# The last of 138 pair stores issued in nine parts of 96, 7, 6, 5, 4, 3, 2, 1 and 4 rows

**Profiler page.** The page is one execution under the profiler, slowest core; times in us unless marked ns, Lnnn a source line. Parts: engine busy times, 40 slices in busy tenths (PEclk is TensorE's granted clock), DMA queues, the critical chain, the costliest instruction groups (busy, mean ns, idle before and its releaser), DMA issues.

```text
span 282.4 us, 3105 instructions; the slowest of 8 cores (275.9 to 282.4 us)
## 1 busy us (share of the span) xinstructions
PE 213.5 (76%) x828; PEld 151.0 (53%) x828; DVE 169.0 (60%) x138; ACT 46.4 (16%) x87; POOL 91.3 (32%) x90
## 2 busy tenths in 40 slices
PE   0096900000599999999999999999999999999930
PEld 0075800000488766666676766666766667666720
DVE  0044300000677787877887878778877878778870
ACT  3143200000031214112113111211121111111000
POOL 0399330000046354623426522342252222232100
PEclk9997975555589999999999999999999999999995
DMA  7999999999999999999999999998999999998993
GB/s 194 294 339 332 330 330 350 303 324 357 387 341 342 350 350 349 352 347 344 350 348 346 343 346 338 344 339 337 343 339 346 336 346 343 350 345 323 365 371 126
DMA packets 25791, 94.17 MB, mean 333 GB/s; under 512 B 2864, under 2 KB 2864, under 8 KB 25776
## 3 DMA queue, kind: packets, MB, share of 16 engines
q1 hardware_dynamic: 25776, 93.99, 95.5%
HBM read 21.63 MB, written 72.35 MB: 333 GB/s over the span
## 4 chain that ended last, share of the span: by engine, by line
DMA 44%; PE 27%; SPq 17%; DVE 7%; issue 2%; DVEq 0%
DMA out<-stage 44%; PE products L190 27%; SPq L119 11%; SPq L122 7%; DVE stage L206 7%; DVEq L205 0%; DVEq L201 0%; SPq L127 0%; DVEq L204 0%
## 5 line engine op out<-in xcount | busy, mean ns | idle before, releaser
L206 DVE TENSOR_TENSOR stage<-products,x_sb 128x1024 f32<-128x1024 f32 x138 | 169.0, 1225 | 105.9 <-DMA out<-stage 66.3
L190 PE MATMUL products<-left_hi,w_lo 128*128 128x512 f32 x276 | 96.2, 430 | 57.2 <-DVE stage L206 39.4
L167 POOL TENSOR_TENSOR w_lo<-w_sb,w_hi 128x256 fp32r<-128x256 f32 x69 | 51.1, 741 | 163.1 <-ACT w_hi L149 163.0
L190 PEld LDWEIGHTS products<-left_hi,w_lo 128*128 128x128 f32 x276 | 44.5, 193 | 94.5 <-issue 91.6
L190 PE MATMUL products<-left_lo,w_hi 128*128 128x512 f32 x276 | 88.0, 400 | 0.0
L190 PE MATMUL products<-left_hi,w_hi 128*128 128x512 f32 x276 | 87.7, 399 | 0.0
L149 ACT ACTIVATE w_hi<-w_sb 128x256 fp32r<-128x256 f32 x69 | 28.8, 418 | 210.0 <-PE products L190 203.7
L190 PEld LDWEIGHTS products<-left_lo,w_hi 128*128 128x128 f32 x276 | 53.2, 193 | 12.5
L190 PEld LDWEIGHTS products<-left_hi,w_hi 128*128 128x128 f32 x276 | 53.2, 193 | 12.4
L162 POOL TENSOR_TENSOR left_lo<-x_sb,left_hi 128x1024 fp32r<-128x1024 f32 x17 | 40.6, 2392 | 8.4 <-ACT left_hi L140 8.4
L140 ACT ACTIVATE left_hi<-x_sb 128x1024 fp32r<-128x1024 f32 x17 | 17.6, 1047 | 1.5 <-DMA x_sb<-x 1.4
## 6 DMA issues: line engine op xcount, KB each, us to landing
out<-stage SPq DMA_DIRECT2D x138, 512.0 KB, 9.4
x_sb<-x SPq DMA_DIRECT2D x24, 512.0 KB, 17.7
w_sb<-w SPq DMA_DIRECT2D x16, 512.0 KB, 19.5
w_sb<-w SPq DMA_DIRECT2D x1, 640.0 KB, 20.2
```

Of the source, the lines that this page charges most:

```text
L167: nc.gpsimd.tensor_tensor(w_lo[:, k % SPLIT_RING, :], w_sb[:, at], w_hi[:, k % SPLIT_RING, :].bitcast(F32), AluOpType.subtract).then_inc(w ...
L190: done = nc.tensor.matmul(products[:, p % product_ring, cut], stationary, moving[:, s % LEFT_RING, cut], start=m == 0, stop=m == len(passe ...
L206: nc.vector.tensor_tensor(stage[:, p % STAGE_RING, :], products[:, p % product_ring, :], x_sb[:, j, :], AluOpType.mult).then_inc(multiplie ...
```

**Starting point.**

- time, median of 2 runs: 284.28 us (283.98 to 284.58)
- the profiled execution's own time: 283.89 us
- its span, slowest core (core 6): 282.4 us
- spans of cores 0, 2, 4, 6: 281.9, 281.1, 282.3, 282.4 us
- spans of cores 1, 3, 5, 7: 276.0, 276.9, 275.9, 276.3 us
- PE, VectorE, GpSimd, ScalarE busy: 76%, 60%, 32%, 16% of the span
- DMA moved: 94.17 MB, mean 333 GB/s
- chain that ended last: DMA 44%, PE 27%, SyncE's queue 17%, VectorE 7%

**Task.**

```python
# r_x: (4096, 24, 128) f32, L0_rec_W: (276, 128, 128) f32
pairs = np.array(list(itertools.combinations(range(F), 2)))
pi, pj = pairs[:, 0], pairs[:, 1]
xi, xj = x[:, pi, :], x[:, pj, :]
p = jnp.einsum('bpe,pef->bpf', xi, W) * xj
```

**Change tried.** The stores of the first 137 pairs stay as they are. The last pair's 128 rows go out in nine stores one after the other, of 96, 7, 6, 5, 4, 3, 2, 1 and 4 rows, each with a semaphore of its own. The 96 rows are spread over all 16 DMA engines, 6 on each. A store of n rows with n under 16 lies on the first n engines, one row on each. SyncE waits at the end for the seven buffers' earlier stores and then for the nine parts.

```diff
+LAST_CUTS = (96, 7, 6, 5, 4, 3, 2, 1, 4)
...
+        last_stored = [sem(f"last_stored{k}") for k in range(len(LAST_CUTS))]
...
-            for p in range(n_pairs):
+            for p in range(n_pairs - 1):
 
                 sp.wait_ge(multiplied, p + 1)
                 sp.dma_start(out[p], stage[:, p % STAGE_RING, :]).then_inc(stored[p % STAGE_RING], 16)
 
+            last, at = n_pairs - 1, 0
+            sp.wait_ge(multiplied, n_pairs)
+            for k, n in enumerate(LAST_CUTS):
+                sp.dma_start(out[last, at:at + n], stage[at:at + n, last % STAGE_RING, :]
+                             ).then_inc(last_stored[k], 16)
+                at += n
+
             for r in range(STAGE_RING):
-                sp.wait_ge(stored[r], 16 * len(range(r, n_pairs, STAGE_RING)))
+                sp.wait_ge(stored[r], 16 * len(range(r, n_pairs - 1, STAGE_RING)))
+            for k in range(len(LAST_CUTS)):
+                sp.wait_ge(last_stored[k], 16)
```

**Estimate beforehand.** The prediction took DMA engines draining the last stores to bound the end. A 0.3 us gain from two rows fewer, against 0.1 to 0.3 us of completion writes and waits, summed to about -0.1 us: 284.2 us, range 283.3 to 285.3.

**Effect.** Run time stayed within half a per cent, up by 0.26%.

The kernel after the change takes 284.63 us (median of 23 runs, 283.83 to 285.63), the one before 283.99 us (22 runs, 283.39 to 284.6). The ratio is 1.0026, with a 95% interval of 1.0017 to 1.0034. That is slower by about 0.7 us, small, but clear of the noise. 284.2 us was forecast.

What follows compares the result with a forecast made beforehand.

Steps and rivals of the forecast that it cites:

- The view of the end: After 277.3 us some two of sixteen DMA engines drain stores alone for 3.6 us, to about 281, at 0.16 us a row.
- a lag of 22 rows: At the end of the kernel each of two late engines is about 22 rows behind the rest; 2 rows can't repair it.
- a late engine among the last nine: In the last pair's store, engines 7 to 15 go from 8 rows to 6: 0.3 us off the path.
- among the first four: Rival: late engines 0 to 3 get 3 to 6 rows more, adding 0.5 to 1.0 us, up to 285.3; one in four.
- 9, 8 and 7 rows for engines 4, 5 and 6: Row count of the last pair on these engines after the change, where each engine had 8 rows before.
- the completion writes and the added waits: At the end, eight more completion writes and eight more waits passed by SyncE cost 0.1 to 0.3 us together.
- Short stores delayed past the end because they are issued last: Rival: short stores behind a queue still full are delayed past 281 us, giving about 285 us; no chance given.

**Why the prediction was wrong.**

**The view of the end was right.** It said that late DMA engines set the end and work alone for some 3.6 us, that a row costs an engine 0.16 us, and that a lag of 22 rows can't be repaired with two. It stands, except that after the change only one engine, not two, was late to the end on the slowest core. After the change a loss of 0.7 us, as large as the measured one, lies between the landing of the last pair but one and the end (1.8 us before, 2.5 us after), and the 96 rows land 0.3 us sooner relative to it than the undivided store did, just as two rows of 0.16 us make.

**The step that failed: where the late engine sits.** The prediction weighed two cases, a late engine among the last nine (two rows fewer, 0.3 us gained) or among the first four (3 to 6 rows more, slower, one chance in four). It counted 9, 8 and 7 rows for engines 4, 5 and 6, and then gave the fifth engine no case of its own. The trace of the changed kernel shows it is just that one on the slowest core. The stores of 7, 6 and 5 rows all use it, and they landed after the 96 rows, at 281.8, 282.2 and 282.7 us. Those of 4 rows and fewer, which don't, were met when their turn came though they were issued later. On another chip the changed kernel waited for the stores of 7 and 6 rows only, so the late engine was the sixth there.

**The size that failed: what a short store costs behind the late engine.** By the prediction's count that engine gets one row more, 0.16 us, and it put the completion writes and the added waits together at 0.1 to 0.3 us. Measured on the slowest core, the three short stores took 1.05 us from the landing of the 96 rows to the last landing. Only 0.5 us of it is the engine at work, three rows of 0.16 us with their completions. The remainder lies between the packets and the landings. The engine's last packet ended near 281.6 us and the landing came at 282.7, 1.1 us later. In the kernel before, the DMA view of core 6 from 279 to 282 us (slices of 0.075 us) has the last row start near 281.25 us; it ended at 281.4 and landed at 281.8, 0.4 us later:

```profile
DMA  2011111111111111110202020101010000000000
```

So the sum is 0.3 us gained on the 96 rows, 1.05 us lost on the short stores, 0.05 us back at the close: 0.7 us slower. The forecast was -0.1 us.

The 1.05 us has two parts. Short stores behind a late engine landed 0.2 us apart in most of the traces, on core 4 of the same execution too; three of them make 0.6 us. The other 0.45 us is in the second and third landing, which came 0.40 and 0.46 us after the one before. What made them slow isn't shown. The trace has a packet of the instruction queue, 8 KB in 0.31 us, right behind the engine's last completion write, at 281.63 us; on core 4 it came 1.3 us before the first of these landings, and they were 0.2 us apart. By this split the change would cost about 0.25 us without the slow landings, an estimate (0.6 - 0.3 - 0.05).

**Main cause, stated outright.** The last wait that a landing ends was moved from a 16-engine store to short stores that include the one engine still behind: 1.05 us for the three of them on the slowest core, against 0.3 us gained. Nine parts by themselves aren't the cause: with 96 rows and then eight stores of 4 rows, which is nine parts too but leaves the fifth and sixth engine alone, only the wait for the 96 rows was ended by a landing on the slowest core. The end came 0.7 us after it, against 1.6 us in the change as first measured, and 1.0 us in the change on the same chip. From the landing of the last pair but one to the end it took 1.5 us in the median of eight cores, and 1.9 us in the change on the same chip, where the stores of 7 and 6 rows landed after the 96 rows on all eight. Its times beside the change's on that chip, 282.66 and 283.49 us, point the same way, but with ratios of 1.0003 and 1.0013 and intervals of 0.2% either side they don't prove it. What shows the place of the loss is the trace, not these times. It shows it for the change on the slowest cores (0 and 2) of one execution; on core 6 of it, where another engine ended the 96 rows, the tail was 1.9 us against 1.8 before.

**The rivals of the prediction.** Late engines among the first four: not seen, since with 96 rows and eight stores of 4 rows, which gives these engines 14 rows and eight completions each, they were done before the 96 rows on the slowest core of both chips that ran it. On three cores of one of these chips that ended 1.2 us or more ahead of the slowest, their last store landed 0.2 to 0.6 us after the 96 rows. Short stores delayed past the end because they are issued last: the issues did take 4.5 us, from 274.9 to 279.3 us, where the prediction had them end by 277.6, and the last ones still landed in time. The added waits: 0.05 us for each one met. With the waits for the five parts of 4, 3, 2, 1 and 4 rows taken ahead of the others, 0.3 us instead of 0.5 us passed from the last landing to the end.

**A guess of mine that fell.** From two gaps of 0.4 us I took a completion behind one row to cost that much everywhere. With eight stores of 16 rows, a completion for every row, the parts landed 0.19 us apart. With six stores of 5 rows behind a late engine they took 0.22 us of waiting each. Why the second and third short store of the changed kernel took 0.4 us where others took 0.2 stays open. The packet of the instruction queue named above stands beside the slow landings in the changed kernel and in that with six stores of 5 rows, but no run here moves it alone.

The Trainium skill, "DMA: Bandwidth & Descriptors", section "Why a DMA increments its semaphore by 16 and not by 1", says that only the engines a hardware-queue DMA uses post a completion, that these are the lowest-numbered ones, and that this write lands only after that engine's data. The first agrees with the page of the profile: packets under 512 B rose from 2864 to 2896, by 32, the sum of 7, 6, 5, 4, 3, 2, 1 and 4. The last would explain a completion that lands well after its packet, as seen here (1.1 us), but no run here isolates it, and it doesn't tell 0.4 us from 1.1.

**What to carry to other kernels.**

Before splitting a final store so as to even out DMA engines, find out which engine is late, and whether it is the same one on every core and chip; here it was not. A store of n rows uses the first n, so give parts of differing n their own semaphores, and see which landings end a wait. What an earlier landing of the large part gains (0.3 us here) can be lost several times over (1.05 us) in short stores on the same engine, and a lag of 20 rows isn't repaired by the last store alone. When a change is worth 0.3%, account for it in the trace from a fixed landing to the end, on the same core and on more than one; the times of another chip may be too wide to tell.

**What was not expected of the hardware.**

- The late engine isn't the same everywhere. By the landings it was the fifth on the slowest core of the first chip, and the sixth on the slowest core of another. Within one execution of the six stores of 5 rows, core 0 had it among the first five and core 3 did not.
- A short store can be slow to issue: of the nine issues of core 2 two took about 1 us (the 6 and 5 rows, the longest 1.08), where a store of 128 rows took 0.33 us. The median of the nine was 0.29 us.

```profile
L136 SPq DMA_DIRECT2D out<-stage x9: 253/291/1080, 274.9 to 279.1; - x9
```

- A last packet and its landing lay 0.4 us apart in one kernel and 1.1 us in the other, so the DMA engines' busy time alone doesn't tell when a store is done.
